# Grouping the single-precision TensorE work of the digcn stages, and moving the transposes and the bias of the exponential stages off TensorE

### What is the reference?

```python
# exponential layer (weights W_left, W_right, W_lin, b_lin, ln_a, ln_b)
u_left = h @ (h @ W_left).T / sqrt(384)      # u_right likewise with W_right
u = u_left * triu(adj) + u_right * triu(adj, 1).T
e = exp(u) * adj
ctx = (e / (e.sum(-1) + 1e-10)) @ (h @ W_lin.T + b_lin)
h = relu((ctx - mean) / (std(ddof=1) + 0.001) * ln_a + ln_b)

# digcn layer
a = softmax(h @ h.T / sqrt(384)) * adj; attn = a / (a.sum(-1) + 1e-10)
ctx = upper(attn) @ (h @ Wl.T + bl) + diag(attn) * (h @ Ws.T + bs) + lower(attn) @ (h @ Wr.T + br)
out = relu(layer_norm(ctx) * g + beta)
```

### Which lines change?

In the digcn stages TensorE's order within a step becomes scores, transpose of `delta`, transposes of the next `x`, then the projections L, R and self, then the context; before, L stood after the scores and R after the transpose of `delta`.

In the exponential stages TensorE transposes nothing any more. `x` and `adj` are loaded with their 32x32 blocks already in transposed places, by four DMAs each whose contiguous runs are 32 numbers (128 bytes), and a DVE transpose turns the 32x32 blocks (`xT32`, `adjT`). `adj` is also loaded as it is. ScalarE makes the high part of `x^T` from SBUF, GpSimd its low part (DVE did before). The bias product of `h` is gone; DVE adds the bias, times the row sum of `e`, to the context (`z`), with a bias row held in all partitions. `h` and `u` get two banks each, and the first `g` chunk of the next pair stands at the end of a pair, behind `u`.

```diff
@@ -247,6 +247,17 @@
...
+def load_blocks(sp, x, dram, K, c, landed):
+    graph = tile_of(dram, K, c)
+    parts = graph.shape[-1] // 128
+    blocks = graph.rearrange("(a i) (k b j) -> b i k a j", a=4, b=4, k=parts)
+    for b in range(4):
+        rows = slice(32 * b, 32 * (b + 1))
+        sp.dma_start(x[rows].rearrange("p (k a j) -> p k a j", k=parts, a=4), blocks[b]).then_inc(landed, 16)
...
@@ -342,16 +353,10 @@
...
-                        pe.wait_ge(S("xT_lo"), T("xT_lo", K, c))
-                        pe.wait_ge(S("hL_lo"), T("hL_lo", K, c - 1))
-                        project(K, bL, 0, c).then_inc(S("hL_ps"), 1)
...
-                    if is_live(K, c):
-                        pe.wait_ge(S("hR_lo"), T("hR_lo", K, c - 1))
-                        project(K, bR, 2, c).then_inc(S("hR_ps"), 1)
...
@@ -360,6 +365,13 @@
...
                         last.then_inc(S("xT_ps"), 1)
+                    if is_live(K, c):
+                        pe.wait_ge(S("xT_lo"), T("xT_lo", K, c))
+                        pe.wait_ge(S("hL_lo"), T("hL_lo", K, c - 1))
+                        project(K, bL, 0, c).then_inc(S("hL_ps"), 1)
+                    if is_live(K, c):
+                        pe.wait_ge(S("hR_lo"), T("hR_lo", K, c - 1))
+                        project(K, bR, 2, c).then_inc(S("hR_ps"), 1)
                     if is_live(K, c):
...
@@ -556,7 +568,7 @@
...
-    bG, (bT, bH, bU, bA, bC) = core.banks[0:3], core.banks[3:8]
+    bG, bH, bU, bC = core.banks[0:3], core.banks[3:5], core.banks[5:7], core.banks[7]
...
@@ -606,13 +623,14 @@
...
                     if is_live(K, c + 4):
-                        sp.wait_ge(S("xT_ps"), T("xT_ps", K, c + 4 - U))
+                        sp.wait_ge(S("xT32"), T("xT32", K, c + 4 - U))
                         sl = (c + 4) % U
-                        sp.dma_start(x[:, sl], tile_of(x_src, K, c + 4)).then_inc(S(f"loaded{sl}"), 16)
+                        load_blocks(sp, x[:, sl], x_src, K, c + 4, S(f"blocks{sl}"))
                     if is_live(K, c + 3):
                         sp.wait_ge(S("mask_r"), T("mask_r", K, c + 3 - U))
-                        sp.wait_ge(S("adjT_ps"), T("adjT_ps", K, c + 3 - U))
+                        sp.wait_ge(S("adjT"), T("adjT", K, c + 3 - U))
                         sl = (c + 3) % U
+                        load_blocks(sp, adjB[:, sl], core.adj_in, K, c + 3, S(f"adjblocks{sl}"))
                         sp.dma_start(adj[:, sl], tile_of(core.adj_in, K, c + 3)).then_inc(S(f"adjacency{sl}"), 16)
...
@@ -640,14 +658,17 @@
...
-                def body(K, c):
-                    if c % 2 == 0 and is_live(K, c):
-                        pe.wait_ge(S("xT_lo"), T("xT_lo", K, c + 1))
-                        pair_product(K, c, 0)
+                def first_chunk(K, c):
+                    pe.wait_ge(S("xT_lo"), T("xT_lo", K, c + 1))
+                    pair_product(K, c, 0)
+                def body(K, c):
...
-                        pe.wait_ge(S("t"), T("t", K, c - 3))
+                        pe.wait_ge(S("rsum"), T("rsum", K, c - 3))
+                        pe.wait_ge(S("z"), T("z", K, c - 3))
...
@@ -657,42 +678,33 @@
...
-                        pe.wait_ge(S("h_lo"), T("h_lo", K, c - 1))
-                        pe.matmul(bH[:, 0:D], core.ones[:, :], core.bias[:, bias], start=True, stop=False)
+                        pe.wait_ge(S("h_lo"), T("h_lo", K, c - 2))
...
-                            last = mm3(pe, bH[:, 0:D], [xh[:, kt], xl[:, kt]], [wh[:, 2, kt], wl[:, 2, kt]],
-                                       False, kt == KT - 1)
+                            last = mm3(pe, bH[c % 2][:, 0:D], [xh[:, kt], xl[:, kt]], [wh[:, 2, kt], wl[:, 2, kt]],
+                                       kt == 0, kt == KT - 1)
...
-                        pe.wait_ge(S("w"), T("w", K, c - 1))
+                        pe.wait_ge(S("w"), T("w", K, c - 2))
...
-                            last = mm3(pe, bU[:, 0:2 * N].rearrange("p (a b) -> p a b", a=2), [xh[:, kt], xl[:, kt]],
+                            last = mm3(pe, bU[c % 2][:, 0:2 * N].rearrange("p (a b) -> p a b", a=2), [xh[:, kt], xl[:, kt]],
...
-                    if is_live(K, c + 1):
-                        pe.wait_ge(S(f"adjacency{(c + 1) % U}"), B("adjacency", K, c + 1, U, 16))
-                        pe.wait_ge(S("adjT"), T("adjT", K, c))
-                        pe.transpose(bA[:, 0:N], adj[:, (c + 1) % U], core.ident[:, :]).then_inc(S("adjT_ps"), 1)
-                    if is_live(K, c + 3):
-                        pe.wait_ge(S(f"loaded{(c + 3) % U}"), B("loaded", K, c + 3, U, 16))
-                        pe.wait_ge(S("xT_lo"), T("xT_lo", K, c + 2))
-                        for kt in range(KT):
-                            last = pe.transpose(bT[:, kt * N:(kt + 1) * N], x[:, (c + 3) % U, kt * 128:(kt + 1) * 128],
-                                                core.ident[:, :])
-                        last.then_inc(S("xT_ps"), 1)
-                steps(pe, body, 2, head=3)
+                    if c % 2 == 1 and is_live(K, c + 1):
+                        first_chunk(K, c + 1)
+                steps(pe, body, 2, head=1)
...
+                        act.wait_ge(S("u_ps"), T("u_ps", K, c - 1))
...
-                        act.activation(h[0][:, c % 2, 0:D], bH[:, 0:D], ACT.Copy).then_inc(S("h_hi"), 1)
+                        act.activation(h[0][:, c % 2, 0:D], bH[c % 2][:, 0:D], ACT.Copy).then_inc(S("h_hi"), 1)
...
@@ -701,6 +713,10 @@
...
+                    if is_live(K, c + 2):
+                        act.wait_ge(S("xT32"), T("xT32", K, c + 2))
+                        act.wait_ge(S("u_ps"), T("u_ps", K, c - 1))
+                        act.activation(xT_of(c + 2)[0], xT32[:, c % 2], ACT.Copy).then_inc(S("xT_hi"), 1)
...
@@ -712,22 +728,16 @@
...
-                        act.activation(t[:, c % 2], bC[:, 0:D], ACT.Identity, bias=col(c, NQ), scale=col(c, Q))\
+                        act.activation(t[:, c % 2], z[:, c % 2], ACT.Identity, bias=col(c, NQ), scale=col(c, Q))\
...
-                    if is_live(K, c + 1):
-                        act.wait_ge(S("adjT_ps"), T("adjT_ps", K, c + 1))
-                        act.activation(adjT[:, (c + 1) % 2], bA[:, 0:N], ACT.Copy).then_inc(S("adjT"), 1)
-                    if is_live(K, c + 3):
-                        act.wait_ge(S("xT_ps"), T("xT_ps", K, c + 3))
-                        act.activation(xT_of(c + 3)[0], tiles(bT), ACT.Copy).then_inc(S("xT_hi"), 1)
...
-                steps(act, body, 3, head=3)
+                steps(act, body, 3, head=2)
...
@@ -741,15 +751,19 @@
...
                         pool.tensor_tensor(mask[:, c % 2, 0], adjT[:, c % 2], core.lowtri[:, :], ALU.mult).then_inc(S("mask_l"), 1)
+                    if is_live(K, c + 2):
+                        pool.wait_ge(S("xT_hi"), T("xT_hi", K, c + 2))
+                        pool.tensor_tensor(xT_of(c + 2)[1], xT32[:, c % 2], xT_of(c + 2)[0].bitcast(fp32), ALU.subtract)\
+                            .then_inc(S("xT_lo"), 1)
+                    if is_live(K, c - 1):
+                        pool.wait_ge(S("eT_hi"), T("eT_hi", K, c - 1))
+                        pool.tensor_tensor(eTs[1][:, (c - 1) % 2], ea[:, :], eTs[0][:, (c - 1) % 2].bitcast(fp32), ALU.subtract).then_inc(S("eT_lo"), 1)
                     if is_live(K, c - 2):
...
                         pool.tensor_tensor(col(c, SD), col(c, VE), core.scalar(SQRT), ALU.pow).then_inc(S("sigma"), 1)
-                    if is_live(K, c - 1):
-                        pool.wait_ge(S("eT_hi"), T("eT_hi", K, c - 1))
-                        pool.tensor_tensor(eTs[1][:, (c - 1) % 2], ea[:, :], eTs[0][:, (c - 1) % 2].bitcast(fp32), ALU.subtract).then_inc(S("eT_lo"), 1)
                     if is_live(K, c - 3) and closing:
...
@@ -778,7 +793,11 @@
...
                         dve.wait_ge(S("ctx"), T("ctx", K, c - 2))
-                        dve.bn_stats(col(c, ST, 6), bC[:, 0:D]).then_inc(S("bn"), 1)
+                        dve.wait_ge(S("t"), T("t", K, c - 4))
+                        dve.scalar_tensor_tensor(z[:, c % 2], row[:, :], bC[:, D:D + 1], bC[:, 0:D], op0=ALU.mult,
+                                                 op1=ALU.add).then_inc(S("z"), 1)
+                        dve.wait_ge(S("z"), T("z", K, c - 2))
+                        dve.bn_stats(col(c, ST, 6), z[:, c % 2]).then_inc(S("bn"), 1)
...
@@ -796,7 +815,7 @@
...
-                        dve.tensor_tensor(w[:, :, :], bU[:, 0:2 * N].rearrange("p (a b) -> p a b", a=2),
+                        dve.tensor_tensor(w[:, :, :], bU[(c - 1) % 2][:, 0:2 * N].rearrange("p (a b) -> p a b", a=2),
...
@@ -847,16 +866,20 @@
...
                         dve.wait_ge(S("h_hi"), T("h_hi", K, c))
-                        dve.tensor_tensor(h[1][:, c % 2, 0:D], bH[:, 0:D], h[0][:, c % 2, 0:D].bitcast(fp32),
+                        dve.tensor_tensor(h[1][:, c % 2, 0:D], bH[c % 2][:, 0:D], h[0][:, c % 2, 0:D].bitcast(fp32),
```

(16 more changed lines are left out.)

### What does the profiler show before the change?

The page is one execution under the profiler, slowest core; times in us unless marked ns, Lnnn a source line. Parts: engine busy times, 40 slices in busy tenths (PEclk is TensorE's granted clock), DMA queues, the critical chain, the costliest instruction groups (busy, mean ns, idle before and its releaser), DMA issues. The chain is left out here.

```text
span 3182.7 us, 75526 instructions
## 1 busy us (share of the span) xinstructions
PE 3016.2 (95%) x22592; PEld 2937.7 (92%) x22592; DVE 2213.9 (70%) x6921; ACT 1802.5 (57%) x4952; POOL 1956.3 (61%) x2914
## 2 busy tenths in 40 slices
PE   8999995999999997999996999996999997999998
PEld 8999994999999987999996999996999997999997
DVE  6777774777777774666664777775666665777776
ACT  5555554877887773444442555553555554555555
POOL 4666664788888883555563666664444444566665
PEclk9999997999999998999998999998999998999999
DMA  4332222222222212222212332322221121222222
GB/s 158 90 91 88 88 80 67 62 62 66 66 63 60 66 44 78 67 66 63 67 51 83 97 92 91 94 85 73 64 63 60 61 63 61 80 88 87 88 91 65
DMA packets 205726, 241.12 MB, mean 76 GB/s; under 512 B 22850, under 2 KB 203074, under 8 KB 205506
## 3 DMA queue, kind: packets, MB, share of 16 engines
q1 hardware_dynamic: 205636, 239.99, 24.6%
HBM read 164.40 MB, written 75.50 MB: 75 GB/s over the span
## 5 line engine op out<-in xcount | busy, mean ns | idle before, releaser
L241 PE MATMUL bank<-w_hi,xTh 128*128 128x384 f32 x2304 | 777.4, 337 | 0.0
L242 PE MATMUL bank<-w_lo,xTh 128*128 128x384 f32 x2304 | 776.6, 337 | 0.0
L243 PE MATMUL bank<-w_hi,xTl 128*128 128x384 f32 x2304 | 774.8, 336 | 0.0
L241 PE MATMUL bank<-xTh,w_hi 128*128 128x256 f32 x1728 | 502.4, 291 | 2.1 <-DVE xTl L1133 1.2
L243 PE MATMUL bank<-xTh,w_lo 128*128 128x256 f32 x1728 | 491.6, 284 | 0.0
L242 PE MATMUL bank<-xTl,w_hi 128*128 128x256 f32 x1728 | 491.5, 284 | 0.0
L241 PEld LDWEIGHTS bank<-w_hi,xTh 128*128 128x128 f32 x2304 | 436.4, 189 | 0.0
L242 PEld LDWEIGHTS bank<-w_lo,xTh 128*128 128x128 f32 x2304 | 434.3, 188 | 0.0
L243 PEld LDWEIGHTS bank<-w_hi,xTl 128*128 128x128 f32 x2304 | 434.0, 188 | 0.0
L1054 ACT ACTIVATE e<-a,hs 128x128 f32<-128x128 f32 x768 | 298.0, 393 | 114.1 <-DVE hs L1147 114.1
L241 PEld LDWEIGHTS bank<-xTh,w_hi 128*128 128x128 f32 x1728 | 334.3, 193 | 2.9 <-DVE xTl L1133 2.5
(11 more groups left out here) (166 smaller groups left out, 8286.9 us busy)
## 6 DMA issues: line engine op xcount, KB each, us to landing
x<-scratch SPq DMA_DIRECT2D x320, 192.0 KB, 2.4
scratch<-o SPq DMA_DIRECT2D x192, 192.0 KB, 1.9
res<-scratch SPq DMA_DIRECT2D x192, 192.0 KB, 2.4
adj<-adj SPq DMA_DIRECT2D x384, 64.0 KB, 2.0
scratch<-y SPq DMA_DIRECT2D x128, 192.0 KB, 1.9
x<-x SPq DMA_DIRECT2D x64, 192.0 KB, 2.5
res<-x SPq DMA_DIRECT2D x64, 192.0 KB, 2.3
out<-o SPq DMA_DIRECT2D x64, 192.0 KB, 1.9
```

The costliest lines, as they stand in the source:

```text
L241: pe.matmul(out, lhs[0], rhs[0], start=first, stop=False)
L242: pe.matmul(out, lhs[0], rhs[1], start=False, stop=False)
L243: return pe.matmul(out, lhs[1], rhs[0], start=False, stop=last)
```

### How long did it take before?

| | before |
|---|---|
| median time | 3184.04 us |
| profiled execution, time / span | 3184.81 / 3182.7 us |
| busy: TensorE (PE) | 3016.2 us (95%) |
| busy: VectorE (DVE), GpSimd (POOL), ScalarE (ACT) | 2213.9 (70%), 1956.3 (61%), 1802.5 us (57%) |
| DMA packets of the dynamic queue | 205,636, 239.99 MB, 24.6% of the 16 engines' time |
| exponential stages, both: idle of TensorE at the transposes of `x`, waiting for the load | 29.7 us in 2 waits |
| DVE `xTl`, 128x384 (L858) | 0.56 us each |
| POOL low part of `e`, 128x128 (L752) / of `eT`, 128x256 (L440) | 0.46 / 0.741 us each |

### What was expected?

The prediction took TensorE to bound every stage. From 3184 us it subtracted 51, 29 in stage 2 and 22 in stage 3, with zero for the digcn stages and stage starts, giving 3133 us, range 3090 to 3240.

### What happened to the run time?

New time over old: 1.0121, so slower.

The changed kernel takes 3222.64 us (median of 4 runs, 3221.24 to 3224.42), the kernel before 3183.72 us in the same session (4 runs, 3181.97 to 3185.78): a ratio of 1.0121, 95% interval 1.0109 to 1.0133, so 39 us slower. Forecast were 3133 us and a gain. The stated range of 3090 to 3240 us holds the measured time; the direction was wrong.

A forecast was written before the change was run, and what follows sets the result against it.

The forecast's parts named there:

- TensorE loses 0.63 us a tile: Exponential stages: four transposes (0.45 us) and bias product (0.18) leave TensorE, 0.63 of 7.0 us a tile, 80 us.
- DVE at 5.4 and 6.1 us a tile, GpSimd at 5.1 and 5.8: Stages 2 and 3: expected busy time a tile after the change; DVE had 4.6 and 5.3, GpSimd gains about 1.0.
- Stage 2 at 6.55 and stage 3 at 6.7 us a tile: Exponential stages: expected pace, above TensorE's 6.4 as DVE and GpSimd wait in order; saves 29 and 22 us.
- A term at nothing: SyncE's issues: Block loads: the forecast priced packets on the DMA engines and gave no time for SyncE to issue them.
- Digcn stages gain nothing: Digcn stages: grouping transposes gains zero, as a visit to single precision has no price; L comes 0.45 us later.
- Stage starts unchanged: Starts of stages: taken as zero, though block loads may also come later there.
- Block loads as the way to a slower end: Loads: 2048 packets a tile at 60 ns make DMA set 8.5 to 9.2 us, some 3420 us; slower 0.23 overall.

### Why was the prediction wrong?

The main cause: the change made the low part of x^T late and put it on GpSimd. Before, DVE made it for tile c+3 in step c (one step handles one tile), a full step of the program and 2.4 us of the timeline ahead of the product that reads it, and TensorE waited for that operation 4.6 us in all. After, GpSimd makes it for tile c+2 in step c, behind the gain, the shift and two masks, and TensorE's first chunk of the next pair needs it at the end of that same step. Outside the two stage starts TensorE waited for it 79 us in 62 waits.

In stage 2 that closes a round through three engines that keep to their order: 8.85 us on TensorE, 1.3 us on ScalarE (copy of `h`, then `t`), 4.05 us on GpSimd. Its 14.3 us are longer than the 12.75 us of TensorE's work and than the 14.0 us a pair took before. With the copy of `h` moved ahead of `t` in odd steps and the low part cut from 384 columns to 16, the kernel took 3161.6 us against 3195.9 with the move alone, and a pair of stage 2 fell by 0.79 us where the operation lost 0.75. For stage 2 this shows the cause, but stage 2 lost only 11 of the 39 us.

Stage 3 lost 27. The trace has a round of 15.04 us there, through DVE's whole row from the low part of `h` to `nq` (6.9 us, without a pause), `t`, GpSimd's row with the low part of x^T in it, `nq`, `t` and the copy of `h`. Moving that copy ahead of `t` took stage 3 from 15.05 to 14.41 us a pair, 20 us of the 27, which bears this round out; the cut of the low part then gave 0.28 us a pair. What the low part on GpSimd costs stage 3 by itself was not measured.

- **TensorE loses 0.63 us a tile, 80 us.** Right in kind: a pair went from 106 to 96 matmuls, and TensorE's work to 12.75 us, 6.4 a tile. Its busy time in the whole kernel fell by 64.6 us.
- **DVE at 5.4 and 6.1 us a tile, GpSimd at 5.1 and 5.8.** Measured 5.2 and 5.9 on DVE, 5.2 and 6.2 on GpSimd (busy share times 7.18 and 7.52 us a tile). The amounts of work were judged within 0.4 us.
- **Stage 2 at 6.55 and stage 3 at 6.7 us a tile, from those loads.** This is the step that failed. They took 7.18 and 7.52. I took the busy sums, all at most 6.4 us, and added 0.15 and 0.3 us for engines that wait for each other in order; those two terms measured 0.8 and 1.1. I did not follow which result TensorE would next wait for and what had to run ahead of it. The diff had it: the index of the low part went from c+3 to c+2, and the first chunk moved to the end of the step. That the sums do not decide was shown: with the bias back on TensorE, DVE had 0.61 us a tile less work (and TensorE 0.17 more) and the kernel took 3230.8 us, 8 more; with the low part on DVE, GpSimd had 1.03 us less and it took 3228.4.
- **A term at nothing: SyncE's issues.** The forecast counted the packets of the block loads and not the time to issue them. In stage 3 of the kernel after, SyncE goes from one store to the next in 7.06 us where it waits for nothing, 4.8 us of them for the block loads. With the copy of `h` moved, and with the low part cut as well, it waits for nothing and takes 7.06, 7.40, 7.10 and 7.24 us in turn, 7.2 on average. That row alone is longer than the 6.7 us a tile that was forecast for stage 3. It did not set the changed kernel's 7.52: with plain loads a pair of stage 3 took 15.09 us.
- **Digcn stages gain nothing.** Nearly: alone, the new order took 3176.8 us against 3183.5, 0.035 us a tile.
- **Stage starts unchanged.** From the first load of `x` to the first store stage 2 takes 42.7 us instead of 38.5, and from its last store to the first of stage 3 51.1 instead of 47.6: 8 us that I had set to zero.
- **Block loads as the way to a slower end, at 60 ns a packet.** The kernel did become slower, but not by this: plain loads in their place gave 3220.2 us. An added 128-byte packet took 6.7 ns of engine time, a ninth of the figure I had carried over from packets of 1.2 KB.

Open: what holds stage 3 near 14.4 us a pair once the rounds are shorter. The likely one is SyncE. Its row makes 14.4 us a pair, the same to 0.01 us in two kernels whose other work differs (the copy moved; the low part cut as well), and 14.41 is what the first of them measured in stage 3; so the cut may have given only 0.28 us there because of it. This is argued and not shown: DVE waited for loads of `x` only 0.9 us in 4 waits in the second and, past the start of the stage, not at all in the first, DVE itself is busy 84 to 87% there, and plain loads were tried on the changed kernel only. Nor was a kernel tried in which the low part is again made a full step ahead.

### What carries over to other kernels?

When work is taken off the busiest engine, write down for its next waits the whole path to the operand: which operations stand ahead of it on each in-order engine, back to the same instruction of the last turn. If that round is longer than the engine's remaining work, the round is the new period, and neither busy shares nor the removed work say anything about it. An operand's lead (c+3 or c+2) is part of the cost of a move: keep it, or count the producer's full queue into the path. The engine that issues the DMAs has such a row too (7.2 us a tile here when it waits for nothing), and the table of busy time by engine leaves it out. Where two such rounds are close, shortening one gives only the difference: moving the copy of `h` took 1.15 us a pair out of one path and gave 27 us, not the 74 of 64 pairs.

### What did the runs show of the hardware?

- DVE and GpSimd took turns at SBUF. DVE's `y` (one or two SBUF inputs, 128x384) took 0.35 to 0.68 us in the kernel after and 1.06 to 1.37 us when it began just behind GpSimd's 1.0 us subtraction `xTl`, ending 0.2 us after it, while the subtraction took no longer. The other way round, with `y` begun 0.01 us ahead in the kernel after (1952.20 against 1952.21), the subtraction took 1.42 us and `y` 0.55. The Trainium skill, SBUF — State Buffer, in the section "Who interferes with whom", says that DVE and GpSimd share a pair of ports and that the second to start blocks until the first ends; the trace agrees, 1.06 us against 0.35.
- Small packets were cheap: 6.7 ns of engine time for each packet added when plain loads became loads of 128-byte runs. The Trainium skill, DMA: Bandwidth & Descriptors, section "Specifications", wants 512 bytes or more for full rate; here runs of 512 bytes and more, those of the plain loads, changed nothing in the kernel's time (3220.2 against 3222.6 us).
- A block load costs its issuer: SyncE was taken up 2.93 us by the four issues of one `x` tile, against 0.33 us for a plain one. In stage 3 all issues of a tile took 7.06 to 7.40 us; the changed kernel let SyncE wait about 0.65 us a pair.
- The digcn step (by the stores, mean of the three digcn stages) fell from 7.38 to 7.34 us with two visits of TensorE to small single-precision work fewer. The edit also moved the projections, so that the visits are what cost it is not shown.
